# Feed-forward phase of a graph stack: second weights' remainders in chunk pieces, activation table asked for early, last group's products and norms by halves

**Profiler page.** One profiled execution on the slowest core, in us unless ns is written; L12 is line 12 of the kernel. 1 busy time (PEld: TensorE's weight loads), 2 busy tenths in 40 slices (PEclk: granted clock), 3 DMA queues, 4 the chain that ended last, 5 costly groups with the idle time before them and its releaser, 6 DMA issues. The chain is left out here.

```text
span 2384.0 us, 54186 instructions
## 1 busy us (share of the span) xinstructions
PE 2321.4 (97%) x19488; PEld 2098.0 (88%) x19488; DVE 1510.1 (63%) x3759; ACT 1136.3 (48%) x2678; POOL 1068.0 (45%) x1201
## 2 busy tenths in 40 slices
PE   7999999999999998999999999699999999999997
PEld 6899999999999987888888888589999999999996
DVE  7777777777777764555555555645555555555555
ACT  5666666666666654666666666522222222222222
POOL 4866666666666651222222222323333433333434
PEclk9999999999999999999999999999999999999999
DMA  4111111111111112222222222411111111111110
GB/s 157 52 46 54 45 54 45 51 48 49 49 46 53 44 60 76 70 70 69 68 69 69 68 68 69 145 48 44 41 44 55 45 41 52 40 41 58 43 44 27
DMA packets 107190, 138.14 MB, mean 58 GB/s; under 512 B 12448, under 2 KB 103840, under 8 KB 107040
## 3 DMA queue, kind: packets, MB, share of 16 engines
q1 hardware_dynamic: 107040, 136.04, 18.2%
HBM read 98.25 MB, written 37.75 MB: 57 GB/s over the span
## 5 line engine op out<-in xcount | busy, mean ns | idle before, releaser
L1748 ACT ACTIVATE c_hid<-c_p_f,c_b_col 128x512 f32<-128x512 f32 x192 | 132.5, 690 | 511.2 <-PE c_p_f L1887 505.3
L1794 DVE CAST c_hid_hi<-c_hid 128x512 fp32r<-128x512 f32 x192 | 105.4, 549 | 316.7 <-ACT c_hid L1748 316.7
L1904 PE MATMUL c_p_f<-c_w_hi,c_hid_hi 128*128 128x384 f32 x768 | 258.9, 337 | 4.3 <-DVE c_hid_lo L1796 4.3
L443 POOL TENSOR_TENSOR a_hlr_lo<-a_hlr,a_hlr_hi 128x384 fp32r<-128x384 f32 x256 | 256.9, 1025 | 12.2 <-ACT a_hlr_hi L572 12.2
L1905 PE MATMUL c_p_f<-c_w_lo,c_hid_hi 128*128 128x384 f32 x768 | 258.9, 337 | 0.0
L1906 PE MATMUL c_p_f<-c_w_hi,c_hid_lo 128*128 128x384 f32 x768 | 257.7, 336 | 0.0
L1885 PE MATMUL c_p_f<-c_xT_hi,k_w_hi 128*128 128x512 f32 x576 | 232.7, 404 | 1.2 <-DVE c_xT_lo L1780 1.2
L1696 POOL TENSOR_TENSOR c_r_rms<-c_mean_sq,k_exponent 128x1 f32<-128x1 f32 x64 | 49.2, 769 | 406.4 <-DVE c_mean_sq L1813 406.4
L1887 PE MATMUL c_p_f<-c_xT_hi,k_w_lo 128*128 128x512 f32 x576 | 227.6, 395 | 0.0
L1886 PE MATMUL c_p_f<-c_xT_lo,k_w_hi 128*128 128x512 f32 x576 | 226.2, 393 | 0.0
L450 POOL TENSOR_TENSOR a_rstd<-a_var,k_exponent 128x1 f32<-128x1 f32 x128 | 70.3, 549 | 257.2 <-ACT a_normed L579 256.1
(11 more groups left out here) (298 smaller groups left out, 7053.3 us busy)
## 6 DMA issues: line engine op xcount, KB each, us to landing
x_scratch<-k_x_out SPq DMA_DIRECT2D x128, 192.0 KB, 2.3
c_x_in<-x_scratch SPq DMA_DIRECT2D x32, 768.0 KB, 4.6
a_xT_in<-in_x_T_dram SPq DMA_DIRECT2D x64, 192.0 KB, 2.4
k_x_ring<-in_x_dram SPq DMA_DIRECT2D x64, 192.0 KB, 2.9
k_x_ring<-x_scratch SPq DMA_DIRECT2D x64, 192.0 KB, 2.6
b_x_res<-x_scratch SPq DMA_DIRECT2D x64, 192.0 KB, 3.0
out_dram<-c_o_out SPq DMA_DIRECT2D x64, 192.0 KB, 1.9
a_adj_in<-in_adj_dram SPq DMA_DIRECT2D x64, 64.0 KB, 1.8
```

Source lines behind the costliest of these rows:

```text
L443: pool.tensor_tensor(hlr_lo[:, m, :], hlr[:, m, :], hlr_hi[:, m, :].bitcast(F32), ALU.subtract).then_inc(done, 1)
L1748: act.activation(hid[:, :], p_f1[par][:, :], ACT.Silu, bias=b1_col[:, f:f + 1]).then_inc(s_silu, 1)
L1794: dve.tensor_copy(hid_hi[par][:, :], hid[:, :]).then_inc(s_hid_hi, 1)
L1904: pe.matmul(p_f2[b][:, 0:D], hid_hi[par][:, c], w2_hi[:, f, :], start=(f == 0), stop=False)
```

**Timings so far.**

| what | value |
|---|---|
| time, median of 3 runs | 2389.7 us (2386.9 to 2389.76) |
| the profiled execution, its own time | 2385.75 us |
| its span in the trace | 2384.0 us |
| TensorE busy (matmul) | 2321.4 us, 97% |
| VectorE, ScalarE, GpSimd busy | 63%, 48%, 45% |
| mean of VectorE's cast of a chunk (L1794), 192 of them | 549 ns |
| mean of VectorE's subtraction of a chunk (L1796), 192 of them | 823 ns |
| TensorE's second products (L1904, L1905, L1906) | 258.9, 258.9 and 257.7 us |

**Computes.**

```python
# x2: the block's input after attention and its norm; x1: the input of the second layer
ff = jax.nn.silu(x2 @ w1 + b1) @ w2 + b2
y = x2 + ff
y = y * jax.lax.rsqrt(jnp.mean(y * y, axis=-1, keepdims=True) + 1e-6)
y = alpha2 * y + gamma2
out = _layernorm(x1 + y, axis=-1)          # eps 1e-5, no gain, no shift
```

**Modification.**

- The remainders of the second and third part of the second weights are subtracted by GpSimd in eight pieces, one for each chunk (128x384), instead of two (128x1536); TensorE waits for the piece of its chunk and no longer for a part.
- ScalarE begins the phase, before its first copies, with a silu of one column into a spare tile that nothing reads.
- In the last group TensorE makes the second product of chunk 10 for batches 0 and 1 only, then chunk 11 for batches 0 and 1, then chunks 10 and 11 for batches 2 and 3.
- The norms of the last group no longer follow the order by steps that the other groups have: VectorE and GpSimd take batches 0 and 1 first, with the sums of batches 2 and 3 after the scaling of the first two.

```diff
--- before.py
+++ after.py
@@ -1560,6 +1560,7 @@
         var_eps = [sb(f"c_var_eps{b}", [128, 1]) for b in range(GB)]
         rstd = [sb(f"c_rstd{b}", [128, 1]) for b in range(GB)]
         filler = sb("c_filler", [128, 1])
+        filler_act = sb("c_filler_act", [128, 1])
         o_out = [sb(f"c_o_out{b}", [128, D]) for b in range(GB)]
 
         def bank(name):
@@ -1634,6 +1635,7 @@
         x1_v = x1.rearrange("(g b) s d -> g s b d", b=GB)
         x2_v = x2.rearrange("(g b) s d -> g s b d", b=GB)
 
+        PER_PART = FC // KC
         W_PARTS = [tuple(half[:, k * (FC // KC):(k + 1) * (FC // KC), :].rearrange("p c n -> p (c n)")
                          for half in (w2_hi, w2_lo)) for k in range(KC)]
 
@@ -1680,10 +1682,12 @@
 
             @block.gpsimd
             def _(pool):
-                for k in range(1, KC):
+                for f in range(PER_PART, FC):
+                    k, c = divmod(f, PER_PART)
+                    c = slice(c * D, (c + 1) * D)
                     hi, lo = W_PARTS[k]
                     pool.wait_ge(s_whi, k + 1)
-                    pool.tensor_tensor(lo, w_raw[k][:, :], hi.bitcast(F32), ALU.subtract).then_inc(s_wlo_pool, 1)
+                    pool.tensor_tensor(lo[:, c], w_raw[k][:, c], hi[:, c].bitcast(F32), ALU.subtract).then_inc(s_wlo_pool, 1)
                 pool.wait_ge(s_small, 16)
 
                 def finals(i, p):
@@ -1720,8 +1724,32 @@
                         pool.wait_ge(s_x1[p], i * 16 + 16)
                         pool.tensor_tensor(x1_in[p][:, b, :], x1_in[p][:, b, :], rows[:, 2, :], ALU.add).then_inc(s_xg, 1)
 
+                def root(b):
+                    pool.wait_ge(s_ms, n_batch - GB + b + 1)
+                    pool.tensor_tensor(r_rms[b][:, :], mean_sq[b][:, :], exponent[:, :], ALU.pow).then_inc(s_rms, 1)
+
+                def add_residual(b):
+                    pool.wait_ge(s_z, n_batch - GB + b + 1)
+                    pool.wait_ge(s_xg, n_batch - GB + b + 1)
+                    pool.tensor_tensor(z[b][:, :], z[b][:, :], x1_in[1][:, b, :], ALU.add).then_inc(s_sum, 1)
+
+                def deviation(b):
+                    pool.wait_ge(s_var, n_batch - GB + b + 1)
+                    pool.tensor_tensor(rstd[b][:, :], var_eps[b][:, :], exponent[:, :], ALU.pow).then_inc(s_rstd, 1)
+
                 all_groups(pool, group)
-                finals(NG // 2, 0)
+                root(0)
+                root(1)
+                add_residual(0)
+                add_residual(1)
+                root(2)
+                deviation(0)
+                root(3)
+                add_residual(2)
+                deviation(1)
+                add_residual(3)
+                deviation(2)
+                deviation(3)
 
             @block.scalar
             def _(act):
@@ -1732,6 +1760,7 @@
                                    t_bank(b, first)[:, 0:D].rearrange("p (k n) -> p k n", k=KC),
                                    ACT.Copy).then_inc(s_t_hi, 1)
 
+                act.activation(filler_act[:, :], exponent[:, :], ACT.Silu)
                 for b in range(GB):
                     transposed_hi(0, 0, b, True)
 
@@ -1796,17 +1825,14 @@
                     dve.tensor_tensor(hid_lo[par][:, :], hid[:, :], hid_hi[par][:, :].bitcast(F32),
                                       ALU.subtract).then_inc(s_hid_lo, 1)
 
-                def sums(i, p):
-
-                    for b in range(GB):
-                        n = batches(i, p, b)
-                        dve.wait_ge(s_xb, n + 1)
-                        if b < GB - 1:
-                            dve.wait_ge(s_f2[b], groups(i, p) + 1)
-                        else:
-                            dve.wait_ge(s_hid_used, chunks(i, p, FC))
-                        dve.tensor_tensor(y[b][:, :], p_f2[b][:, 0:D], x2_in[p][:, b, :], ALU.add).then_inc(s_y, 1)
-
+                def sums(i, p, b):
+                    n = batches(i, p, b)
+                    dve.wait_ge(s_xb, n + 1)
+                    if b < GB - 1:
+                        dve.wait_ge(s_f2[b], groups(i, p) + 1)
+                    else:
+                        dve.wait_ge(s_hid_used, chunks(i, p, FC))
+                    dve.tensor_tensor(y[b][:, :], p_f2[b][:, 0:D], x2_in[p][:, b, :], ALU.add).then_inc(s_y, 1)
 
                 def mean_square(n, b):
                     dve.wait_ge(s_sq, n + 1)
@@ -1855,11 +1881,33 @@
                             transposed_lo(i, p + 1, T_STEP[f])
                         if not is_first(i, p):
                             finals(i, p, f)
-                    sums(i, p)
+                    if not is_last(i, p):
+                        for b in range(GB):
+                            sums(i, p, b)
 
                 all_groups(dve, group)
-                for f in range(FC):
-                    finals(NG // 2, 0, f)
+                first = n_batch - GB
+                done = 16 * (NG - 1)
+                for b in (0, 1):
+                    sums(NG // 2 - 1, 1, b)
+                mean_square(first, 0)
+                mean_square(first + 1, 1)
+                scale_rms(first, 0)
+                scale_rms(first + 1, 1)
+                sums(NG // 2 - 1, 1, 2)
+                sums(NG // 2 - 1, 1, 3)
+                statistics(first, 0)
+                mean_square(first + 2, 2)
+                statistics(first + 1, 1)
+                mean_square(first + 3, 3)
+                scale_rms(first + 2, 2)
+                normalise(first, 0, done)
+                scale_rms(first + 3, 3)
+                normalise(first + 1, 1, done)
+                statistics(first + 2, 2)
+                statistics(first + 3, 3)
+                normalise(first + 2, 2, done)
+                normalise(first + 3, 3, done)
 
             @block.tensor
             def _(pe):
@@ -1890,23 +1938,29 @@
                 def out_product(i, p, f):
 
                     n = chunks(i, p, f)
-                    par = f % 2
                     pe.wait_ge(s_hid_lo, n + 1)
-                    if is_first(i, p) and f % (FC // KC) == 0:
-
-                        part = f // (FC // KC)
-                        pe.wait_ge(s_wlo if part == 0 else s_wlo_pool, max(part, 1))
-                    for b in range(GB):
-                        if f == 0:
+                    if is_first(i, p) and f == 0:
+                        pe.wait_ge(s_wlo, 1)
+                    elif is_first(i, p) and f >= PER_PART:
+                        pe.wait_ge(s_wlo_pool, f - PER_PART + 1)
+                    if is_last(i, p) and f == FC - 2:
+                        work = [(f, b) for b in range(GB // 2)]
+                    elif is_last(i, p) and f == FC - 1:
+                        work = [(f, b) for b in range(GB // 2)] + [(g, b) for g in (f - 1, f) for b in range(GB // 2, GB)]
+                    else:
+                        work = [(f, b) for b in range(GB)]
+                    for g, b in work:
+                        if g == 0:
 
                             wait(pe, s_y, batches(i, p, b) - (GB - 1))
                         c = slice(b * S, (b + 1) * S)
-                        pe.matmul(p_f2[b][:, 0:D], hid_hi[par][:, c], w2_hi[:, f, :], start=(f == 0), stop=False)
-                        pe.matmul(p_f2[b][:, 0:D], hid_hi[par][:, c], w2_lo[:, f, :], start=False, stop=False)
-                        mm = pe.matmul(p_f2[b][:, 0:D], hid_lo[par][:, c], w2_hi[:, f, :], start=False, stop=(f == FC - 1))
+                        hi, lo = hid_hi[g % 2], hid_lo[g % 2]
+                        pe.matmul(p_f2[b][:, 0:D], hi[:, c], w2_hi[:, g, :], start=(g == 0), stop=False)
+                        pe.matmul(p_f2[b][:, 0:D], hi[:, c], w2_lo[:, g, :], start=False, stop=False)
+                        mm = pe.matmul(p_f2[b][:, 0:D], lo[:, c], w2_hi[:, g, :], start=False, stop=(g == FC - 1))
                         if b == GB - 1:
                             mm.then_inc(s_hid_used, 1)
-                        elif f == FC - 1:
+                        elif g == FC - 1:
                             mm.then_inc(s_f2[b], 1)
 
                 for b in range(GB):
```

**Forecast.** TensorE was taken to bound the feed-forward phase, leaving only its first 20 us and last 16 us to gain from. 2.9 + 1.5 + 0.4 + 0.5 = 5.3 us gave 2384.4 us, range 2381.5 to 2387.5.

**Outcome.** Change in run time: -0.21%.

The kernel after took 2383.7 us (median; 2379.67 to 2387.11 over 13 runs) against 2387.57 us for the kernel before (2384.25 to 2391.15, 13 runs): ratio 0.9979, 95% interval [0.9972, 0.9986]. 0.21% of 2387.57 us is 5.0 us, and the interval allows 3.3 to 6.7 us; the two medians alone differ by 3.9 us. The profiled execution took 2384.18 us, with a span of 2382.4 us.

What follows compares the result with a forecast made beforehand.

Steps and rivals of the forecast that it cites:

- VectorE is shut out for the length of a GpSimd instruction: Feed-forward start: the engines exclude each other per instruction; eight pieces hold VectorE off about 0.9 us at a time.
- 2.9 us from the wait, with 0.6 us of it left: Feed-forward start: TensorE's 3.48 us wait for chunk 1's subtraction shrinks to some 0.6 us, saving 2.9 us.
- 1.5 us from the clock: Feed-forward start: without the long wait TensorE's granted clock does not fall, saving another 1.5 us.
- 0.4 us from the table, since the load would delay ScalarE's first copies: Feed-forward start: the 1.28 us table load, asked for earlier, still delays ScalarE's first copies; 0.4 us net gain.
- 0.5 us sooner at the end: Phase end: reordered norms give back the held-back products' delay of about 1 us; last normalise ends 0.5 us sooner.
- way to the other side: Strongest counter-case: clock falls anyway, table load fully delays ScalarE's copies, second half's norms end 4 us later; 2391 us.
- TensorE began the last chunk 0.19 us after its remainder was there: Phase end: remainder ready 0.19 us before TensorE's last chunk, so holding back products buys the first two batches nothing.

**Why the prediction was right in its sum and wrong in its end.**

The main cause of the gain: in the kernel before GpSimd subtracted the second weights' remainders in two instructions of 3.57 us, and VectorE's cast and subtraction of chunk 1, begun beside them, took 1.90 and 3.80 us, where those of chunk 0, begun before them, took 0.43 and 0.69 us. TensorE waited 3.48 us for the subtraction, and its clock fell. With eight pieces and nothing else changed the kernel took 2384.31 us against 2388.84 us (ratio 0.9981 [0.9972, 0.9990]), and the start of the phase, from its first transpose to the end of chunk 1's second product, 17.82 us instead of 23.02 us.

- **VectorE is shut out for the length of a GpSimd instruction: right.** With two, four or eight instructions for the same elements (3.57, 1.91 and 1.11 us each, median) VectorE's subtraction took 3.80, 2.18 and 1.39 us, and TensorE waited 3.48, 2.00 and 0 us. In all three traces the subtraction, begun some 0.4 us into a GpSimd instruction, ended 0.55 us after it. The Trainium skill has a rule for this in "SBUF — State Buffer", section "Who interferes with whom": the port pair that VectorE and GpSimd share is an exclusive lock, held for the whole instruction, and does not throttle. The three subtractions agree with it.
- **2.9 us from the wait, with 0.6 us of it left: too small.** Cast and subtraction were priced at 1.3 us each. The subtraction took 1.39 us, but the cast 0.43 us, its own length, because it happened to begin 0.04 us before GpSimd's third piece; the casts of chunk 2, begun inside a piece, took 0.63 to 0.93 us. That was luck, and the prediction had not counted on it. Nothing of the wait was left, and chunk 1's second product began 3.64 us sooner with the pieces alone (15.74 us after the first transpose instead of 19.38).
- **1.5 us from the clock: right.** The granted clock was 0.50 (the level of 1.2 GHz) for 3.0 us after the wait of 3.48 us, and 1.00 (2.4 GHz) with the pieces. Of the 5.20 us that the pieces gave to the start, 5.20 - 3.64 = 1.56 us are matmuls that no longer ran at the lower level. With four instructions a wait of 2.00 us was also followed by the lower level, 0.51 for 3.4 us.
- **0.4 us from the table, since the load would delay ScalarE's first copies: too small.** The load ahead of them does put off the first copy, from 0.91 to 1.36 us after the first transpose, but the last copy ends 3.32 us after it before and after the change, for the copies wait for TensorE's transposes. With the load moved beside the pieces, chunk 0's cast came 1.28 us sooner and chunk 1's second product began 0.99 us sooner. The Trainium skill, "ScalarE: Activation LUTs", section "What ACT_TABLE_LOAD costs", puts a load at about 1283 ns; the trace has the same 1.28 us.
- **0.5 us sooner at the end: wrong in its sign.** The last normalise ended 15.12 us after the last chunk's first matmul, against 13.86 us before: 1.26 us later. Half of the step held: the products by halves buy the first two batches nothing (their sums come 0.90 us after that matmul with and without them) and, alone, made the end 1.03 us longer. The step that failed is that the new order gives the loss back. It frees the first square root from the third and fourth sums, 0.80 us, and puts these two sums behind both scalings. GpSimd began its residual add at 2368.91, 0.07 us before VectorE's second scaling at 2368.98, and that scaling took 1.34 us instead of 0.61; so the third sum began 5.28 us after the last chunk's first matmul and the third square root 1.53 us later than before. The path to the end runs through the second half, not the first. The prediction had norms of the second half behind the first's as a part of its way to the other side, at 4 us. With the new order alone, products as before, the end was again 15.12 us. The two losses therefore do not add: the late sums hide the late products.
- **TensorE began the last chunk 0.19 us after its remainder was there: misread.** The 0.19 us are how long the weight load stood idle for the remainder, which ended 0.05 us before the load began (2367.64 and 2367.69). So TensorE was waiting already, if little, and that holding back products buys nothing follows all the same; with half of chunk 10 held back the wait was 0.92 us.

The forecast sum was 5.3 us. What the runs show for its terms is 5.20 us for the pieces, 0.99 us for the table and -1.13 us for the end of the span, 5.06 us together; the timed ratio makes 5.0 us (3.3 to 6.7). The total came out as forecast because the terms at the start that were too small and the term at the end with the wrong sign nearly cancel, and that is luck.

The trace of the kernel after shows 0.53 us more at the start, 16.30 us instead of the 16.83 us that the same instructions took with the end left as it was. There TensorE's clock was low already before the phase began and rose sooner in it: 8 of the first matmuls ran at the lower level instead of 12. So these 0.53 us are not the change's. The rest of the phase, between start and end, is not quite fixed: it took 806.63 us before, 806.52 us after and 806.54 us with the pieces and the early load, but 805.17 us in the trace of the pieces alone. What makes this 1.4 us was not settled.

**What to carry to other kernels.**

Where a GpSimd instruction and VectorE shut each other out, as the two subtractions here, each VectorE instruction that begins while one is under way waits for the end of it, and two VectorE instructions in a row can wait twice (1.90 and 3.80 us here). Cut side work on GpSimd to the length that the waiting engine can spare, even if its total grows (here from 7.09 to 9.17 us). In an end without further work behind it, follow the last batch's chain and not the first's: an order that starts the first half sooner is a loss if it puts the second half's first step behind it. Ask for an activation table where ScalarE waits for another engine anyway.

**What was not expected of the hardware.**

- Whether a VectorE instruction passes between back-to-back GpSimd instructions or waits one out can hang on less than 0.2 us. With eight pieces the cast of chunk 1 began 0.04 to 0.05 us before a piece in three traces, took 0.43 us, and that piece took 1.25 to 1.27 us instead of some 1.02. With four instructions it began 0.10 us after the start of one, and took 2.03 us. Casts of chunk 2, begun inside a piece, took 0.93, 0.93 and 0.63 us and ended 0.28 to 0.29 us after it.
- The fall of TensorE's clock after a wait need not come at once: behind the wait of 2.00 us, with four instructions on GpSimd, the first product ran at 1.00 for 1.3 us and then at 0.51 for 3.4 us, longer than the wait itself.
